# Delta-rule stage of an eight-layer stack: DRAM round trips replaced by block transposes and 0/1 matmuls, 64x64 tiles for its products, instruction order remade

**Trace summary.** One profiled execution on the slowest core, in us unless ns is written; L12 is line 12 of the kernel. 1 busy time (PEld: TensorE's weight loads), 2 busy tenths in 40 slices (PEclk: granted clock), 3 DMA queues, 4 the chain that ended last, 5 costly groups with the idle time before them and its releaser, 6 DMA issues.

```text
span 545.0 us, 15351 instructions; the slowest of 8 cores (534.3 to 545.0 us)
## 1 busy us (share of the span) xinstructions
PE 456.9 (84%) x6672; PEld 300.9 (55%) x6672; DVE 377.3 (69%) x881; ACT 317.2 (58%) x652; POOL 66.0 (12%) x60
## 2 busy tenths in 40 slices
PE   4867887986868999888877877989998998879897
PEld 2532344653433445455554765767766666748764
DVE  4882334589997764848546477568886668989972
ACT  2658999873156669654324104141749998973454
POOL 9220000001025645310000000000000000000000
PEclk9956899898898999979577559897999999999999
DMA  7466000026705000120022000000000000000000
GB/s 218 165 136 138 1 2 1 2 72 148 128 5 116 3 4 4 21 32 15 14 33 35 15 18 10 4 4 2 0 1 0 2 1 1 1 0 1 1 11 29
DMA packets 34016, 18.99 MB, mean 35 GB/s; under 512 B 19164, under 2 KB 32668, under 8 KB 33244
## 3 DMA queue, kind: packets, MB, share of 16 engines
q1 hardware_dynamic: 33948, 18.00, 14.8%
HBM read 11.18 MB, written 6.72 MB: 33 GB/s over the span
## 4 chain that ended last, share of the span: by engine, by line
PE 42%; DVE 23%; ACT 21%; DMA 7%; issue 4%; POOL 1%; SPq 1%; DVEq 0%; ACTq 0%; POOLq 0%
PE ps L904 7%; PE ps L484 5%; PE ps L1180 3%; PE ps L1164 3%; DVE bands L1117 3%; DVE arena L798 3%; ACT L240 3%; PE ps L454 3%; PE ps L1200 3%; DVE bands L1124 3%; PE ps L345 3%; ACT arena L500 2%; ACT arena L507 2%; PE ps L342 2%; DMA gram_out<-arena 2%
## 5 line engine op out<-in xcount | busy, mean ns | idle before, releaser
L454 PE MATMUL ps<-bands 128*128 128x256 bf16 (+1 forms) x256 | 47.3, 280 | 18.5 <-ACT arena L500 12.3
L509 ACT ACTIVATE arena<-ps,eps 128x512 f32<-128x512 f32 x64 | 42.3, 686 | 20.0 <-PE ps L454 19.4
L820 POOL TENSOR_TENSOR arena<-arena 128x512 f32<-128x512 f32 x32 | 40.7, 1290 | 57.3 <-PE ps L484 29.6
L904 PE MATMUL ps<-arena,bands 32*32 32x16 f32 (+1 forms) x1984 | 34.1, 204 | 15.3 <-DVE arena L982 9.1
L454 PEld LDWEIGHTS ps<-bands 128*128 128x128 bf16 x256 | 18.1, 102 | 50.4 <-ACT arena L500 23.6
L798 DVE TENSOR_REDUCE arena<-ps 128x2 f32<-128x512 f32 x64 | 40.8, 685 | 6.7 <-PE ps L751 6.6
L904 PEld LDWEIGHTS ps<-arena,bands 32*32 32x32 f32 x1984 | 27.4, 124 | 29.6 <-issue 15.8
L634 DVE TENSOR_TENSOR arena<-arena,const_sb 128x1024 f32<-128x1024 f32 x16 | 19.1, 1222 | 28.7 <-ACT arena L507 28.7
L1117 DVE TENSOR_TENSOR bands<-arena,ps 128x2048 f32<-128x2048 f32 x16 | 35.9, 2282 | 1.6 <-ACT arena L1219 1.6
L1200 PE MATMUL ps<-w_sb,arena 128*128 128x512 f32 x64 | 33.7, 614 | 3.7 <-ACT bands L1245 2.0
L1124 DVE TENSOR_TENSOR bands<-VX,arena 128x2048 f32<-128x2048 f32 x16 | 36.4, 2288 | 0.3
(11 more groups left out here) (268 smaller groups left out, 969.2 us busy)
## 6 DMA issues: line engine op xcount, KB each, us to landing
bands<-q_out SPq DMA_DIRECT2D x8, 384.0 KB, 4.8
w_sb<-weights_dram SPq DMA_DIRECT2D x1, 2284.0 KB, 15.1
q_out<-arena SPq DMA_DIRECT2D x8, 192.0 KB, 2.5
bands<-k_out SPq DMA_DIRECT2D x4, 384.0 KB, 5.8
q_out<-arena SPq DMA_DIRECT2D x8, 128.0 KB, 2.5
const_sb<-consts_dram SPq DMA_DIRECT2D x1, 768.0 KB, 8.1
k_out<-arena SPq DMA_DIRECT2D x4, 192.0 KB, 2.2
const_sb<-consts_dram SPq DMA_DIRECT2D x1, 592.0 KB, 7.4
```

The costliest lines, as they stand in the source:

```text
L454: ins = pe.matmul(ps[:, BANK, t * SEQ:(t + 1) * SEQ - lo], KX[:, hk, t * P:(t + 1) * P], QX[:, h, lo:SEQ], start=True, stop=True)
L509: act.activation(PR[:, n % RING, 0:width], scores, ACT.Exp, scale=scale, bias=ZERO)\
L820: e.tensor_tensor(PS[:, s:s + 2, :], PR[:, n:n + 2, 0:SEQ], PR[:, n:n + 2, SEQ:2 * SEQ], ALU.add)\
L904: ins = pe.matmul(out[two], lhs[two], rhs[two], skip_group_check=True, **flags)
```

**Starting point.**

| what | value |
|---|---|
| time, median of 3 runs | 547.62 us (545.87 to 560.43) |
| the profiled execution: its own time; span of its slowest core (core 3) | 546.77 us; 545.0 us |
| spans of the eight cores | 534.3 to 545.0 us |
| granted clock, median of cores 0 to 3 / 4 to 7 | 0.910 / 0.931 |
| PE busy, instructions | 456.9 us (84%), 6672 |
| DVE busy, instructions | 377.3 us (69%), 881 |
| ACT busy, instructions | 317.2 us (58%), 652 |
| chain that ended last, by engine | PE 42%, DVE 23%, ACT 21%, DMA 7%, issue 4% |
| largest line of that chain | PE L904, 7% |
| 215 to 375 us (s_layer of all lanes), PE idle | 27.3 of 160 us |

**Computes.**

```python
x = x + attention_a(layernorm(x)); x = x + lora_ffn(layernorm(x))
x = x + attention_b(layernorm(x)); x = x + lora_ffn(layernorm(x))
x = x + deltanet(layernorm(x))                     # the stage of the change
x = x + latent_ffn(layernorm(x)); x = x + hawk(layernorm(x)); x = x + latent_ffn(layernorm(x))

def deltanet(x):                                   # H = 8 heads of 16
    q, k, v = x @ Wq, x @ Wk, silu(x @ Wv)         # per head
    k = k / max(norm(k), 1e-12)
    beta = sigmoid(x @ Wb)
    for t in range(256):                           # S: (16, 16) for each head
        S = S + beta[t] * outer(k[t], v[t] - k[t] @ S)
        o[t] = q[t] @ S
    return layernorm(o) * ln_w + ln_b
```

**Modification.** Gram and inverse no longer go through DRAM. Gram, negated and scaled by beta in one VectorE operation, is transposed in 32x32 blocks by VectorE and then permuted by four 128x128 matmuls with 0/1 matrices (`swap`) into PSUM, from which the inverse is computed; the inverse goes back in the same way, four such matmuls and a block transpose, and is scaled by beta behind it. Beta is produced on all 128 partitions by one matmul with repeated weights. The four 32x32 matmuls of a chunk become two of 64x64 (`quads`) for the products with the inverse, the steps, the state updates and the corrections; those of Gram and of the last reads stay 32x32. The 64-row operands are made wide with zeros by extra ScalarE and VectorE operations with strip masks. The transpose of K and V (L930) is issued behind the inverse. The masks are made once at the start, and all five order strings are new, over the whole kernel.

```diff
+        of_four = sb("of_four", [P, 4])
+        strip_even = sb("strip_even", [P, 2])
+        strip_minus = sb("strip_minus", [P, 2])
         turn_ident = sb("turn_ident", [P, STRIP])
+        turn_wide = sb("turn_wide", [P, 2, STRIP])
+        swap = sb("swap", [P, 2, 2, P])
...
+            T_t = wide[:, 0:4 * SEQ].rearrange("p (c j t) -> p c j t", c=CHUNKS, j=4)
+            steps_t = wide[:, 0:4 * SEQ].rearrange("p (c a n) -> p c a n", c=CHUNKS, a=2)
+            K_wide = wide[:, 8 * SEQ:12 * SEQ].rearrange("p (c a n) -> p c a n", c=CHUNKS, a=2)
+            TK_wide = wide[:, 12 * SEQ:16 * SEQ].rearrange("p (c a n) -> p c a n", c=CHUNKS, a=2)
+            TV_wide = arena[:, 4 * SEQ:8 * SEQ].rearrange("p (c a n) -> p c a n", c=CHUNKS, a=2)
+            TV = VX[:, 1, :].rearrange("p (c n) -> p c n", c=CHUNKS)
+            beta_rows = small[:, 2, :]
...
-                    e.matmul(half(3, DH), W("d_b"), xn, start=True, stop=True).then_inc(sem("d_qb"), 1)
+                    e.wait_ge(*after("d_beta_weights"))
+                    e.matmul(half(3), beta_weights, xn, start=True, stop=True).then_inc(sem("d_qb"), 1)
...
+                    e.tensor_copy(beta_weights.rearrange("p (h s) -> p h s", h=DH), W("d_b").unsqueeze(2).broadcast_to([P, DH, CHUNK]))\
+                        .then_inc(sem("d_beta_weights"), 1)
...
-                gram_sb, gram_blk, neg_gram = sq, lnv, rstd
-                inverse, products, scaled, inverse_rows = tc, arena[:, 10 * SEQ:12 * SEQ], sq, lnv
+                neg, neg_turned, neg_gram = sq, lnv, half(2)
+                inverse, products, scaled, rows_turned, inverse_rows = tc, arena[:, 10 * SEQ:12 * SEQ], sq, lnv, rstd
...
+                def quads(pe, out, lhs, rhs, **flags):
+                    for at in range(0, P, 2 * STRIP):
+                        four = slice(at, at + 2 * STRIP)
+                        ins = pe.matmul(out[four], lhs[four], rhs[four], skip_group_check=True, **flags)
+                    return ins
...
+                    yield 0.5
+                    e.wait_ge(*after("d_beta"))
+                    e.wait_ge(masks_made, 5)
+                    e.tensor_tensor(beta_spread.rearrange("p (c t) -> p c t", c=CHUNKS), beta_sb.rearrange("p (c t) -> p c t", c=CHUNKS),
+                                    ident_16[:, :].unsqueeze(1).broadcast_to([P, CHUNKS, CHUNK]), ALU.mult).then_inc(sem("s_beta_spread"), 1)
                     yield 3
-                    e.wait_ge(*after("s_gram_kept"))
+                    e.wait_ge(*after("s_gram"))
+                    e.scalar_tensor_tensor(neg.rearrange("p (t c) -> p t c", c=CHUNKS),
+                                           gram_and_reads[:, :, 0, :].rearrange("p c t -> p t c"), -1.0,
+                                           beta_sb.rearrange("p (c t) -> p t c", c=CHUNKS), ALU.mult, ALU.mult).then_inc(sem("s_neg"), 1)
                     e.tensor_tensor(reads, gram_and_reads[:, :, 1, :], seen_16[:, :].unsqueeze(1).broadcast_to([P, CHUNKS, CHUNK]), ALU.mult)\
                         .then_inc(sem("s_reads"), 1)
+                    e.wait_ge(*after("s_neg"))
+                    e.transpose(neg_turned, neg).then_inc(sem("s_turned"), 1)
+                    e.wait_ge(*after("s_beta_spread"))
+                    e.tensor_reduce(beta_rows, beta_spread.rearrange("p (c t) -> p c t", c=CHUNKS), AX_X, ALU.add).then_inc(sem("s_beta_rows"), 1)
...
-                    e.wait_ge(*after("s_even"))
-                    e.wait_ge(*after("s_odd"))
-                    e.wait_ge(*after("d_v_kept"))
-                    e.transpose(KV.rearrange("p c n -> p (c n)"), KV_t.rearrange("p c j t -> p (c j t)")).then_inc(sem("s_kv"), 1)
                     yield 12
-                    e.wait_ge(*after("s_gram_loaded"))
-                    e.wait_ge(*after("s_beta_loaded"))
+                    e.wait_ge(*after("s_swapped"))
                     e.wait_ge(*after("s_diagonal"))
-                    a = neg_gram.rearrange(blocks, a=CHUNK)
-                    yield from link(e, "dve", e.scalar_tensor_tensor(a, gram_blk.rearrange(blocks, a=CHUNK), -1.0,
-                                                          beta_blk.unsqueeze(2).broadcast_to([P, CHUNK, CHUNK]), ALU.mult, ALU.mult))
-
-
                     yield from link(e, "dve", e.tensor_copy(view(inverse, 1, [2 * CHUNK + 2, CHUNK // 2]),
                                                  view(neg_gram, CHUNK, [2 * CHUNK + 2, CHUNK // 2])))
...
-                        yield from link(e, "dve", e.tensor_reduce(view(inverse, b, block, [CHUNK, b], [1, b]),
-                                                       terms.rearrange("p (n s t k) -> p n s t k", n=n, s=b, t=b), AX_X, ALU.add))
+                        ins = e.tensor_reduce(view(inverse, b, block, [CHUNK, b], [1, b]),
+                                              terms.rearrange("p (n s t k) -> p n s t k", n=n, s=b, t=b), AX_X, ALU.add)
                         b *= 2
-                    e.tensor_tensor(scaled.rearrange(blocks, a=CHUNK), inverse.rearrange(blocks, a=CHUNK),
-                                    beta_blk.unsqueeze(2).broadcast_to([P, CHUNK, CHUNK]), ALU.mult).then_inc(sem("s_inverse"), 1)
+                        if b < CHUNK:
+                            yield from link(e, "dve", ins)
+                    ins.then_inc(sem("s_inverse"), 1)
+                    yield 24.5
+                    e.wait_ge(*after("s_even"))
+                    e.wait_ge(*after("s_odd"))
+                    e.wait_ge(*after("d_v_kept"))
+                    e.transpose(KV.rearrange("p c n -> p (c n)"), KV_t.rearrange("p c j t -> p (c j t)")).then_inc(sem("s_kv"), 1)
                     yield 30
-                    e.wait_ge(*after("s_inverse_loaded"))
-                    e.tensor_scalar(T_t[:, :, 0, :], inverse_rows.rearrange(blocks, a=CHUNKS), odd_even[:, 0:1], None, ALU.mult)\
-                        .then_inc(sem("s_inverse_even"), 1)
+                    e.wait_ge(*after("s_swapped_back"))
+                    e.transpose(rows_turned, half(3)).then_inc(sem("s_inverse_rows"), 1)
+                    e.wait_ge(*after("s_beta_rows"))
+                    e.wait_ge(*after("s_inverse_rows"))
+                    e.tensor_tensor(inverse_rows.rearrange("p (c t) -> p c t", c=CHUNKS), rows_turned.rearrange("p (t c) -> p c t", c=CHUNKS),
+                                    beta_rows.unsqueeze(2).broadcast_to([P, CHUNKS, CHUNK]), ALU.mult).then_inc(sem("s_inverse_scaled"), 1)
+                    e.wait_ge(*after("s_inverse_scaled"))
+                    for j in (0, 2):
+                        ins = e.tensor_scalar(T_t[:, :, j, :], inverse_rows.rearrange(blocks, a=CHUNKS), of_four[:, j:j + 1], None, ALU.mult)
+                    ins.then_inc(sem("s_inverse_even"), 1)
                     yield 32
                     e.wait_ge(*after("s_tkv_rest"))
-                    e.tensor_copy(TKV[:, CHUNKS // 2:, :], t_kv[:, CHUNKS // 2:, :]).then_inc(sem("s_tkv_kept"), 1)
+                    later = slice(CHUNKS // 2, CHUNKS)
+                    for i in range(2):
+                        e.tensor_scalar(TK_wide[:, later, i, :], t_kv[:, later, 0:STRIP], strip_even[:, i:i + 1], None, ALU.mult)
+                    e.tensor_copy(TV[:, later, :], t_kv[:, later, STRIP:]).then_inc(sem("s_tkv_kept"), 1)
                     yield 34
                     e.wait_ge(*after("s_steps"))
-                    e.tensor_tensor(steps_t, turn_ident[:, :].unsqueeze(1).broadcast_to([P, CHUNKS, STRIP]), step_ps, ALU.subtract)\
-                        .then_inc(sem("s_steps_kept"), 1)
+                    for i in range(2):
+                        ins = e.scalar_tensor_tensor(steps_t[:, :, i, :], step_ps, strip_minus[:, i:i + 1],
+                                                     turn_wide[:, i, :].unsqueeze(1).broadcast_to([P, CHUNKS, STRIP]), ALU.mult, ALU.add)
+                    ins.then_inc(sem("s_steps_kept"), 1)
                     for c in range(1, CHUNKS):
                         yield 35 + c
                         if c == 1:
...
                             yield 1.5
                         ins = pairs(e, gram_and_reads[:, c], KV_t[:, c, 0:2, :], KQ[:, c], start=True, stop=True)
                     ins.then_inc(sem("s_gram"), 1)
+                    yield 5
+                    e.wait_ge(swap_made, 4)
+                    e.wait_ge(*after("s_reads"))
+                    e.wait_ge(*after("s_turned"))
+                    for j in range(2):
+                        for i in range(2):
+                            ins = e.matmul(half(2).rearrange("p (r j t) -> p j r t", j=2, t=CHUNK)[:, j], swap[:, j, i, :],
+                                           neg_turned.rearrange("p (r i t) -> p r i t", i=2, t=CHUNK)[:, :, i, :],
+                                           start=(i == 0), stop=(i == 1), skip_group_check=True)
+                    ins.then_inc(sem("s_swapped"), 1)
+                    yield 25
```

(101 more changed lines are left out.)

55 lines of the change are left out of this document (34 added, 21 removed).

**Predicted.** It took the lanes' long latencies to set the pace through the delta rule, with TensorE busiest but not full. Sum: 547.6 - 11 (re-layout) - 5 (TensorE) + 4 (vector work) - 7 (gaps, clock, order), about 529 us, range 513 to 543.

**Effect.** Run time went up by 1.6%.

The changed kernel takes 554.5 us (median of 4 runs, 553.25 to 555.5) against 546.75 us before: ratio 1.0156, interval 1.0119 to 1.0192. It is slower by 1.6%, about 8.5 us, where 529 us was forecast. One of the four runs behind the 546.75 us was in the chip's slower state (560.43 us) and is left out of the ratio. That is clear of noise, though inside the 2% band.

A forecast was written before the change was run, and what follows sets the result against it.

The forecast's parts named there:

- The DMA pieces on the chain, 16.5 us, come off: Delta rule: four DMA pieces of Gram and inverse leave the chain that ended last; less 5.5 us for replacements, gain 11 us.
- Three passages on the chain, 5.5 us: Re-layouts replacing DMA: each four 128x128 matmuls, 1.05 us, plus 0.8 us transpose and waits; three on the chain cost 5.5 us.
- Half of 25 us of small matmuls, 13 us, less 8.4 us for permutations, saves 5 us of TensorE: TensorE: 1488 fewer small matmul instructions, counted at half of 25 us, against 8.4 us of permutations; net about 5 us saved.
- Vector work puts 4 us on the path: VectorE and ScalarE: wide operands, masks and scaled halves add some 3 us a lane, 4 us of it on the path.
- Fewer gaps and the new order, 7 us; the clock rises: Fewer gaps raise the clock and the remade order fills some of them: 7 us off, estimated by feel.
- a way to the other side, at 556 us: 64x64 over twice a 32x32's time, TensorE pays 8.4 us, vector work delays states, DMA waits were covered; no separate chance.

**Why the prediction was wrong.**

**The main cause.** The stores and loads through DRAM had cost almost nothing, and TensorE, the busiest engine, pays for what replaced them: in the profile it is busy 27.8 us longer and idle only 19.1 us less. The re-layout alone, with 32x32 tiles, narrow operands and the old order kept, took 562.8 us against 545.3 us before: 17.5 us slower. The same kernel with its 0/1 matmuls left out, so that its blocks stay unpermuted, took 542.35 us, 0.6% under the kernel before. So the transfers, set against the block transposes and the broadcast beta that stand in their place there, were worth some 3 us, and the permutations cost 20.5 us in that form. The rest of the change (64x64 tiles, wide operands, remade order) gave 8.3 us of it back, from 562.8 to the 554.5 us of the changed kernel. That leaves the slowdown of 8 to 9 us.

These shares hold for this way of taking the change apart. The other way, the same rest on top of the kernel with neither transfers nor permutations raised the time by 20 us, from 542.35 to 562.36 us, and the permutations then lowered it by 8 us, to 554.5 us. So the re-layout alone and the rest without transfers and permutations each lie 16 to 17.5 us above the kernel before, both together 8.5 us, and the parts can't be added up.

**"The DMA pieces on the chain, 16.5 us, come off": failed, and this is the step that turned the sign.** With three passages set against them the re-layout was to gain 11 us; alone it lost 17.5 us. The four pieces stood on the chain that ended last, but the chain follows one path back. TensorE's idle time before the stage's small matmuls was ended by VectorE's state copies (9.1 us) and by its own instruction issue (8.9 us), and only 2.2 us of it by a ScalarE step that stands behind a load. With the transfers replaced and nothing else TensorE's idle time was 92.3 us against 88.1 us, and with the permutations gone too 91.0 us. That other lanes' work filled the time of the transfers fits this. A share on the chain was taken for a saving: 16.5 us on it were worth some 3 us.

**"Three passages on the chain, 5.5 us": mis-sized.** The matmuls of all eight passages took 12.6 us of TensorE in the changed kernel, and those of six stood on its chain, 9.0 us. Four matmuls were put at 1.05 us; Gram's took 1.15 us (4.6 us in four lanes) and the inverse's 2.0 us (8.0 us). And the passage is no shortcut: from the end of the inverse to the first product with it the lanes took 8.5 to 13.1 us, where the DMA had taken 6.2 to 8.0 us. That each of its hops (matmuls, block transpose, scaling, masked halves) waits for its place in a busy engine's stream would explain it, but wasn't tested by itself.

**"Half of 25 us of small matmuls, 13 us, less 8.4 us for permutations, saves 5 us of TensorE": failed in sign.** Halving the count was right, the price of one wasn't. The 1488 matmuls of 64x64 took 70.2 us, where 2976 of 32x32 had taken about 54.3 us (67.9 us of all small ones, less the 13.6 us that the unchanged ones take after the change): 15.9 us more. In a full stream a 64x64 took 31 to 32 ns, a 32x32 9.3 to 10.8 ns with 32 columns moved and 15.6 ns with 64: two to over three times, and not once and a half. With 32 of the 64 columns loaded, and half of the output rows written, it took 17.7 ns, and the whole kernel 529.65 us in its one run: the columns loaded, or the outputs that go with them, set the price, and not the columns moved.

**"Vector work puts 4 us on the path": too large.** With 32x32 tiles and the new order, narrow operands in place of the wide ones moved the time from 568.95 to 568.35 us. With 64x64 tiles this wasn't tried.

**"Fewer gaps and the new order, 7 us; the clock rises": the gaps were right, the clock not.** TensorE's idle time fell by 19.1 us, 8.9 us of it time before the small matmuls in which it waited for nothing that the profile shows. With 32x32 tiles and all else as changed there were 16.5 us of such time in the stage, with 64x64 none, and the kernel took 568.95 instead of 554.5 us. The mean clock over the runs was 0.914, and 0.913 to 0.916 in the runs of the kernel before that stand beside the experiments. The order alone is worth 20 us to the changed kernel: with the old one, and the new steps put in where their inputs had been ready, it took 574.45 us. The forecast for all but the re-layout, 5 - 4 + 7 = 8 us off, met the measured 8.3 us by luck: each of its terms was off.

The prediction named a way to the other side, at 556 us. Two of its parts happened, a 64x64 matmul over twice as dear and DMA waits that cost almost nothing. That its time is near the measured one is partly luck: it had TensorE pay 8.4 us where it pays 27.8 us, nothing for removed gaps, and vector work that the runs don't show. It was given too little weight: nothing in the rows excluded it, and TensorE was already busy 84% of the span.

**Left open.** What the permutations cost within the changed kernel isn't settled. With half of them left out it took 553.7 us, with all left out 562.4 us, both against 554.5 us. The second had a lower clock (0.899 against 0.914). Within one execution of the changed kernel a clock of 0.900 in place of 0.926 goes with 11.8 us, so a lower clock of this size can go with most of the 8 us, but what lowered it isn't shown. The 20.5 us of the permutations is shown with 32x32 tiles and the old order only. Nor was the old transfer path tried with 64x64 tiles and an order fitted to it.

**What to carry to other kernels.**

A transfer on the chain of waits is not yet worth its length: ask whether the busiest engine was idle under it, and for whom. Moving work from an idle resource (DMA) to the busiest engine pays only if that engine's waits really end on the transfer. For small matmuls count the columns that are loaded before the instructions; the larger tile still won here under the new order, where the smaller ones left gaps, so look before each group at the idle time that the profile calls "issue", for which it shows no wait. And a schedule is fitted to one set of durations: the changed kernel lost 20 us under the old order, so judge parts of such a change with both orders, and don't add up what the parts gave one by one.

**What the runs showed of the hardware.**

- A 64x64 f32 matmul in a full stream took 31 to 32 ns at granted clock 1.00, whether 32 or 64 columns moved; a 64-row one with 32 columns loaded and half of the outputs took 17.7 ns; a 32x32 one 9.3 to 10.8 ns (32 moved) and 15.6 ns (64 moved). Zero padding to the larger tile is thus no free halving. The Trainium skill, TensorE: Matmul & The Clock Gate, section The mechanism, says that a weight load overlaps with matmuls in flight only in another row group; that would fit, with two such groups in the place of four, but no run here shows it alone.
- In long streams of 32x32 matmuls TensorE stood idle for nothing that the profile shows, which I read as waiting for its own instructions: 8.9 us before the small matmuls of the kernel before, 9.4 us with the re-layout alone, 16.5 us with all of the change but the 64x64 tiles, in pieces of up to 2.7 us. In the changed kernel there was none.
- 0/1 matmuls of the same size, 128x128, took 4.6 us for 32 instructions where the moving operand lies in rows of 16 neighbouring elements, and 8.0 us where its elements are 16 apart.
- Less work on TensorE went with a lower clock in one case and a higher one in others. The changed kernel had 0.914, without its permutations 0.899 (and 8 us more), with half of the columns loaded 0.935; the re-layout alone had 0.921, without its permutations 0.925. Cores of one and the same run differ too: the changed kernel's core 3 had 0.926 and a span of 541.9 us, core 6 had 0.900 and 553.7 us.
